# A four-layer graph network on one core: the block loop's address table packed four to a word

## The chip, the cores and the metric

The kernel runs on 1 core of one Trainium2 chip. A core has a matrix engine (TensorE, PE in the profile), a vector engine (VectorE, DVE), a scalar engine (ScalarE, ACT), GpSimd (POOL) and a sync engine (SyncE, SP) that issues DMAs. Each engine has its own stream of instructions; they meet only at semaphores. The profile writes PEld for TensorE's weight loads, and DVEq for the part of DVE's stream that its queue handles by itself: register operations, register loads, semaphore waits, branches. The metric is the device time of one execution in microseconds, the median of the runs; lower is better.

## What is computed

Four graph layers follow one another over 1250 nodes of 512 features and 21250 edges; each normalizes x, applies a layer and adds the result to x. Cut to what matters here:

```
h = relu(layernorm(x)); x = x + L0(h, src, dst, deg)             # mean over neighbours, two linear maps, layernorm
h = relu(layernorm(x)); x = x + L1(h, edges, edge_weight)        # two graph convolutions with D^-1/2 W D^-1/2
h = relu(layernorm(x)); x = x + L2(h, edges, edge_attr)          # a message per edge, summed by node, then a GRU
h = relu(layernorm(x)); x = x + L3(h, edge_weight1, src, dst)    # segment_sum(h[src] * w1, dst) @ W.T + b
```

Layers 0, 1 and 3 sum over edges with different weights. The kernel doesn't gather rows for them; it builds three dense matrices over node pairs once (edge counts, sums of edge_weight, sums of edge_weight1) and multiplies by these.

## The kernel before, in words

The 1250 nodes are ten tiles of 128, so a node-by-node matrix has 10 × 10 = 100 cells of 128 × 128. Three such matrices lie side by side in `arena` (`matrices`, L133). The stages are: sort the edges by cell and, a second time, by destination tile (up to about 290 us, GpSimd scatters each edge's row to DRAM); meanwhile transpose and fold weights and compute the first linear maps; build the matrices (about 295 to 526 us); degrees, layers 0 and 1; the messages of layer 2 in a second long loop; the GRU; layer 3.

**Building the matrices.** After the sort, edges lie in 272 chunks (CELL_CHUNKS) of 128 edges, and all edges of a chunk belong to one cell. For each chunk: ScalarE makes the one-hot of the sources (`one_hot_sources`, L855, two chunks at a time), DVE the one-hot of the destinations (`hot`, L1657), GpSimd multiplies that by the two edge weights (`weights_turn`, L756, two chunks at a time, with an edge-row scatter of layer 2 in between), TensorE multiplies the one-hots into a 128 × 384 block in PSUM (`build_blocks`, L1183, four banks in turn), and DVE adds this block to the chunk's cell in the three matrices (`add_block`, L1669). The one-hots lie in a ring of eight (TURN), so DVE makes the one-hot of chunk k + 8 after it has added chunk k.

**Which cell a chunk belongs to** is known only on the chip. TensorE puts three tables of 128 numbers into a PSUM bank (the job "tables", L1176 to L1181); DVE copies 272 of them as integers to `places_at` on one partition (L1629: each is 128 × the cell's number, the column where it begins), and behind them the 92 places of the second loop (L1630). `table_values` (L1662) loads numbers of this table into registers of DVE; `add_block` uses such a register as the column of its output.

**The order on DVE.** It is as written. `turn` (L1677) is 16 chunks: one load of 16 registers, and then for each chunk an addition and a one-hot. The first turn and the last are written out with constant indices; the 15 between them are a loop on the chip (`Fori`, L1692), whose indices are computed by register operations. Each addition waits until TensorE has finished the block (`block_done`, L1672, then the register operation at L1675) and until the addition before it has finished (`block_added`, through the helper `at_least`, L73), as two chunks may belong to the same cell. TensorE's bank is free again when the chunk four before has been added.

The second loop (`add_sums`, L1825) loads one number of the same table at a time, with the same helper at L1662; it isn't changed.

`free`, where the change puts its scratch, is the tile that later holds the sorted cell rows (`cellm`, L144); SyncE loads these at L531, after the scatters of GpSimd and after it has stored all rows of the first linear maps, which DVE computes behind the tables.

Of the kernel before, what the change touches and what calls it, by code (L numbers as in the profile page):

```python
# [27 lines left out]
I32 = mybir.dt.int32  # L28
F32R = mybir.dt.float32r
BF16 = mybir.dt.bfloat16  # L30
ALU = mybir.AluOpType
# [3 lines left out]
P = 128  # L35
N = 1250
E = 21250
D = 512
# [10 lines left out]
CELLS = NT * NT  # L49
CELL_CHUNKS = (E + CELLS * (P - 1)) // P  # L50
CELL_CHUNKS = -(-CELL_CHUNKS // 8) * 8
DST_PAIRS = -(-((E + NT * (PAIR - 1)) // PAIR) // 4) * 4
# [11 lines left out]
WIDE = 2 * GROUP  # L64
WHOLE = 3
TURN = 8
EARLY = CELL_CHUNKS // TURN // COL


def at_least(eng, semaphore, value):  # L70

    if not isinstance(value, int) or value > 0:
        eng.wait_ge(semaphore, value)  # L73
# [6 lines left out]
def build_gnn(nc, x_in, src_in, dst_in, attr_in, w_in, w1_in, w_self, w_neigh, b0, gamma0, beta0,  # L80
# [19 lines left out]
    with ExitStack() as ctx:  # L100
        def sb(name, shape, dt=F32):
            return ctx.enter_context(nc.sbuf_tensor(name, shape, dt))
# [40 lines left out]
        free = sb("free", [P, 2 * D + 2 * P])  # L143
# [15 lines left out]
        dinv = sb("dinv", [P, NT])  # L159
        dmask = sb("dmask", [P, NT])  # L160
        tabf = sb("tabf", [P, 4])
        places_at = sb("places_at", [1, CELL_CHUNKS + DST_PAIRS], I32)
        cell_at = places_at[:, 0:CELL_CHUNKS]
        dst_at = places_at[:, CELL_CHUNKS:]
        gidx = sb("gidx", [P, 2 * SPAN], I32)
        cring = tiles[:, 3, 0:2 * SPAN * 4].rearrange("p (a c w) -> p a c w", a=2, c=SPAN)
        pb = [ctx.enter_context(nc.psum_tensor(f"pb{n}", [P, 512], F32)) for n in range(8)]
# [72 lines left out]
        def ohd(k, n):  # L240

            return ohd_a[:, k:k + n] if k < 4 else ohd_b[:, k - 4:k - 4 + n]
# [206 lines left out]
        def dve_bank(job):  # L449
            return pb[4 + V[job] % 4]  # L450
# [17 lines left out]
        def _(sp):  # L468
# [79 lines left out]
            def edge_turn(i, last):  # L548
                for q in range(2):
                    for k in range(4 * q, 4 * q + 4):  # L550
                        sp.wait_ge(e_scattered[k], 16 * i)
                    if not last or q == 0:
                        sp.dma_start(ering[:, 4 * q:4 * q + 4, 0:DE],
                                     edge_v[:, bass.ds(COL * i + 4 * q, 4), :]).then_inc(e_loaded[q], 16)
                    else:
                        k = JV - COL * i
                        sp.dma_start(ering[:, 4:k, 0:DE], edge_v[:, COL * i + 4:JV, :]).then_inc(e_loaded[q], 16)
                        sp.dma_start(ering[0:REST, k, 0:DE], attr_in[JV * P:E, :]).then_inc(e_loaded[q], 16)

            for i in range(1, EARLY):  # L560
                edge_turn(i, False)
# [16 lines left out]
            for t in range(NT - 1):  # L578
                sp.dma_start(xs[:, t], x_in[t * P:(t + 1) * P, :]).then_inc(xe_loaded[t], 16)
            edge_turn(EARLY, False)  # L580
            sp.wait_ge(x_free, 2)
            sp.dma_start(xs[0:LAST, NT - 1], x_in[(NT - 1) * P:N, :]).then_inc(xe_loaded[NT - 1], 16)
            with sp.Fori(EARLY + 1, turns - 1) as i:
                edge_turn(i, False)
# [77 lines left out]
        def _(pool):  # L662
# [93 lines left out]
            def weights_turn(i, with_column=None):  # L756
                for q in range(TURN // 2):
                    pool.wait_ge(dst_hot, TURN * i + 2 * q + 2)
                    hot = ohd(2 * q, 2)
                    nc.gpsimd.tensor_tensor(hot[:, :, 1:3], hot[:, :, 0:1].to_broadcast([P, 2, 2, P]),  # L760
                                            cellm[:, bass.ds(TURN * i + 2 * q, 2), 2:4].unsqueeze(3).to_broadcast([P, 2, 2, P]),
                                            ALU.mult).then_inc(weighted, 1)
                    if q == 1 and with_column is not None:
                        scatter_column(with_column)

            def weights_and_edges(i):

                for k in range(COL):
                    if k % 4 == 0:
                        prepare_edges(i, k // 4)  # L770
                        edges_there(i, k // 4)
                    weights_turn(COL * i + k, k)

            pool.wait_ge(cells_loaded, 16)
            for i in range(EARLY):
                weights_and_edges(i)
            for i in range(COL * EARLY, CELL_CHUNKS // TURN):
                weights_turn(i)

            def scatter_edges(i, q, last=False):  # L780

                prepare_edges(i, q)
                edges_there(i, q, last)
                for k in range(4 * q, 4 * q + 4):
                    scatter_column(k)

            with pool.Fori(EARLY, turns - 1) as i:
                scatter_edges(i, 0)
# [27 lines left out]
        def _(act):  # L816
# [38 lines left out]
            def one_hot_sources():  # L855

                def turn(i):
                    for q in range(TURN // 2):
                        at_least(act, block_done, TURN * i + 2 * q - 6)
                        for k in (2 * q, 2 * q + 1):  # L860
                            ins = nc.scalar.activation(ohs[:, k], iota1[:], ACT.Abs,  # L861
                                                       bias=cellm[:, bass.ds(TURN * i + k, 1), 0:1].rearrange("p a w -> p (a w)"))
                        ins.then_inc(src_distance, 1)
                        act.wait_ge(src_distance, TURN // 2 * i + q + 1)
                        two = ohs[:, 2 * q:2 * q + 2].rearrange("p c s -> p (c s)")
                        nc.scalar.activation(two, two, ACT.Relu, bias=1.0, scale=-1.0).then_inc(src_hot, 1)  # L866
# [581 lines left out]
        def _(dve):  # L1448
            chain = [0]

            def link(ins):

                chain[0] += 1
                ins.then_inc(step, 1)
                dve.wait_ge(step, chain[0])

            vts, vtt, vstt = nc.vector.tensor_scalar, nc.vector.tensor_tensor, nc.vector.scalar_tensor_tensor
# [19 lines left out]
            for q in range(len(O_PARTS) - 1):  # L1477
                c = slice(SPAN * O_PARTS[q], min(SPAN * O_PARTS[q + 1], J))
                n = c.stop - c.start
# [34 lines left out]
            for n in range(len(BATCHES) - 1):  # L1514
                c = slice(SPAN * BATCHES[n], min(SPAN * BATCHES[n + 1], J))
                for span in range(BATCHES[n], BATCHES[n + 1]):
                    k = min(SPAN, J - SPAN * span)
# [108 lines left out]
            norm0(1)  # L1626
            b = dve_bank("tables")
            dve.wait_ge(for_dve, V["tables"] + 1)
            link(nc.vector.tensor_copy(cell_at, b[0:1, 0:CELL_CHUNKS]))  # L1629
            nc.vector.tensor_copy(dst_at, b[0:1, 3 * P:3 * P + DST_PAIRS]).then_inc(dve_read, 1)  # L1630
            dve.wait_ge(dve_read, V["tables"] + 1)
            dve.wait_ge(vec_loaded, 48)
# [24 lines left out]
            def hot(i, k):  # L1657

                vtt(ohd(k % TURN, 1)[:, :, 0], counting.unsqueeze(1),  # L1659
                    cellm[:, bass.ds(2 * TURN * i + k, 1), 1:2].to_broadcast([P, 1, P]), ALU.is_equal).then_inc(dst_hot, 1)  # L1660

            def table_values(table, last):  # L1662

                _, values = nc.values_load_multi_w_load_instructions(
                    table, engines=[mybir.EngineType.DVE], min_val=0, max_val=last,
                    skip_runtime_bounds_check_because="the table's entries are counts, cut to the last place by a minimum")
                return values

            def add_block(i, k, at):  # L1669

                n = 2 * TURN * i + k
                dve.wait_ge(block_done, n + 1)  # L1672
                at_least(dve, block_added, n)
                cell = matrices[:, :, bass.ds(at, P)]
                vtt(cell, pb[k % 4][:, 0:3 * P].rearrange("p (m d) -> p m d", m=3), cell, ALU.add).then_inc(block_added, 1)  # L1675

            def turn(i, last):  # L1677
                at = table_values(cell_at[0:1, bass.ds(2 * TURN * i, 2 * TURN)], (CELLS - 1) * P)
                for k in range(2 * TURN):
                    add_block(i, k, at[k])  # L1680
                    if not last or k < TURN:
                        hot(i, k + TURN)

            counting = pb[4][:, 0:P]
            link(nc.vector.tensor_copy(counting, iota1[:]))
# [2 lines left out]
            turns = CELL_CHUNKS // (2 * TURN)  # L1688
            for k in range(TURN):
                hot(0, k)  # L1690
            turn(0, False)
            with dve.Fori(1, turns - 1) as i:  # L1692
                turn(i, False)
            turn(turns - 1, True)
            dve.wait_ge(block_added, CELL_CHUNKS)

            def degree(m, group):
# [147 lines left out]
            turns = DST_CHUNKS // WIDE  # L1845
# [35 lines left out]
            for t in range(NT):  # L1881
                r, z, n, m = (gates[:, k] for k in range(4))
# [97 lines left out]
```

## Time and profile before

| | us |
|---|---|
| runs, three | 1392.36, 1393.64, 1397.23 |
| median | 1393.64 |
| span of the profiled execution, first to last instruction | 1375.1 |
| DVE busy in it | 1016.7 (74%) |
| TensorE busy in it | 1233.3 (90%) |

Of the profiled execution only the span is given, not a time of its own that holds what lies around it; the median of the runs is 18.5 us above the span. Times in rows are counted from the start of the span. A row of a group of instructions gives the busy time in total, the mean of one, and the idle time of the engine in front of them with what ended it. A row of the chain of waits is one piece of it: start, length, and the engine and line that the end hung on; "issue" is time in which the profile shows nothing that was waited for. Pieces on DVE's queue are short, 20 to 100 ns; successive DVE operations overlap a little at their ends.

### The profile page before, as it was taken

The numbers are of one execution on the slowest core, as the hardware profiler recorded it, in microseconds if no ns is written. First come the engines' busy times: TensorE is split into PE (matmuls) and PEld (weight loads), VectorE is DVE, ScalarE is ACT, GpSimd is POOL, SyncE is SP. The second block draws the span as 40 slices with busy tenths as digits, with TensorE's granted clock in tenths as the row PEclk, the third lists the DMA queues.
The fourth block names the chain that finished last, engine by engine and source line by source line (L and its number), as shares of the span: only waits on it lengthen the run. The fifth ranks groups of instructions, "written<-read, shape, count | busy, mean of one in ns | idle before, by whom it ended". The sixth has DMA issues, their size and how long they took to land.

```text
span 1375.1 us, 20029 instructions
## 1 busy us (share of the span) xinstructions
PE 1233.3 (90%) x4504; PEld 751.2 (55%) x4504; DVE 1016.7 (74%) x1944; ACT 579.8 (42%) x1470; POOL 704.1 (51%) x827
## 2 busy tenths in 40 slices
PE   4867989338989889999999989999999899998998
PEld 2533444113333334456876745555555588886787
DVE  9698355138989989853358689999999899888543
ACT  0211221036666660122001168888888833334211
POOL 0577777767877771676677456666666200000000
PEclk9998999769999999999999999999999999999999
DMA  8851521130000006434222677777777300002231
GB/s 331 314 193 64 179 74 63 55 112 18 25 17 19 17 8 267 134 113 144 88 82 90 220 227 230 239 235 236 238 228 242 78 0 1 0 1 88 77 96 37
DMA packets 87257, 167.93 MB, mean 122 GB/s; under 512 B 16124, under 2 KB 44670, under 8 KB 84644
## 3 DMA queue, kind: packets, MB, share of 16 engines
q1 hardware_dynamic: 59588, 102.72, 22.2%
q0 software_dynamic: 25472, 59.97, 14.0%
q10 hardware_dynamic: 2144, 4.59, 1.2%
q8 instruction: 27, 0.44, 0.1%
q14 instruction: 26, 0.21, 0.0%
HBM read 115.97 MB, written 51.25 MB: 122 GB/s over the span
## 4 chain that ended last, share of the span: by engine, by line
PE 56%; issue 14%; POOL 10%; DVE 10%; DMA 5%; DVEq 2%; POOLq 1%; ACT 1%; SPq 0%; ACTq 0%
PE pb L1324 10%; POOL cell_rows L707 9%; PE pb L1224 6%; PE pb L1216 6%; PE pb L1419 5%; PE pb L1392 4%; PE pb L1393 4%; PE pb L1394 4%; PE pb L1338 3%; DVE arena L1675 3%; DMA cell_rows<-tiles,gidx 2%; PE pb L1340 2%; PE pb L1341 2%; PE pb L1190 2%; PE pb L1108 2%
## 5 line engine op out<-in xcount | busy, mean ns | idle before, releaser
L753 POOL DMA_INDIRECT dst_rows<-ering,gidx x168 | 169.4, 1008 | 103.1 <-issue 73.9
L707 POOL DMA_INDIRECT cell_rows<-tiles,gidx x168 | 169.3, 1008 | 68.0 <-issue 40.3
L1324 PE MATMUL pb<-arena 128*128 128x512 f32 x368 | 190.8, 602 | 2.3 <-ACT arena L975 2.3
L1675 DVE TENSOR_TENSOR arena<-pb,arena 128x384 f32 x272 | 151.8, 558 | 25.7 <-PE pb L1190 23.4
L1190 PE MATMUL pb<-arena 128*128 128x384 f32 x272 | 104.9, 512 | 43.8 <-POOL arena L760 43.8
L861 ACT ACTIVATE arena<-iota,free 128x128 f32<-128x128 f32 x272 | 94.3, 393 | 110.2 <-PE pb L1190 68.8
L806 POOL DMA_INDIRECT arena<-p_rows,arena x96 | 98.9, 1030 | 68.8 <-issue 26.7
L1816 DVE TENSOR_TENSOR arena<-pb,arena 128x512 f32<-128x512 f32 x184 | 122.0, 682 | 7.6 <-DMA arena<-p_rows,arena 5.3
L1190 PE MATMUL pb<-tiles,arena 128*128 128x384 f32 x272 | 102.4, 504 | 20.1 <-DVE arena L1675 18.3
L806 POOL DMA_INDIRECT arena<-p_rows,ws x88 | 91.4, 1038 | 44.5 <-issue 24.1
L1340 PE MATMUL pb<-high,low 128*128 128x512 f32 x138 | 108.0, 783 | 2.2 <-DVE arena L1831 1.7
L1823 DVE SCALAR_TENSOR_TENSOR low<-arena,high 128x512 fp32r<-128x512 f32 x138 | 94.9, 687 | 12.2 <-ACT high L982 10.8
L1190 PEld LDWEIGHTS pb<-arena 128*128 128x128 f32 x272 | 44.8, 192 | 103.8 <-ACT arena L866 81.7
L1393 PE MATMUL pb<-gru_low,high 128*128 128x512 f32 x240 | 93.5, 390 | 0.0
L760 POOL TENSOR_TENSOR arena<-arena,free 128x512 f32<-128x512 f32 x68 | 70.9, 1043 | 43.6 <-DVE arena L1659 41.6
L1108 PE MATMUL pb<-ws,tiles 128*128 128x512 f32 x200 | 89.2, 593 | 1.9 <-ACT tiles L820 1.9
L1216 PE MATMUL pb<-arena 128*128 128x256 f32 x400 | 88.2, 380 | 2.0 <-DVE arena L1755 1.4
L982 ACT ACTIVATE high<-arena 128x512 fp32r<-128x512 f32 x138 | 84.9, 615 | 7.1 <-DVE arena L1816 7.0
L1190 PEld LDWEIGHTS pb<-tiles,arena 128*128 128x128 f32 x272 | 44.3, 188 | 78.0 <-issue 38.2
L1216 PEld LDWEIGHTS pb<-arena 128*128 128x128 f32 x400 | 75.8, 190 | 16.0 <-issue 3.3
L1419 PE MATMUL pb<-parts 128*128 128x512 f32 x300 | 72.3, 399 | 5.9 <-DVE parts L1879 4.2
L824 ACT ACTIVATE one_rstd<-one_rstd 128x1 f32<-128x1 f32 x50 | 10.1, 203 | 153.2 <-DVE one_rstd L1607 89.5
(306 smaller groups left out, 2583.3 us busy)
## 6 DMA issues: line engine op xcount, KB each, us to landing
dst_rows<-arena SPq DMA_DIRECT2D x6, 2046.0 KB, 17.5
ering<-in_edge_attr_dram SPq DMA_DIRECT2D x41, 256.0 KB, 3.0
arena<-adj SPq DMA_DIRECT2D x10, 640.0 KB, 4.0
arena<-dst_rows SPq DMA_DIRECT2D x24, 264.0 KB, 4.2
arena<-wt_gru SPq DMA_DIRECT2D x48, 128.0 KB, 3.9
ws<-dst_rows SPq DMA_DIRECT2D x22, 264.0 KB, 4.2
arena<-in_x_dram SPq DMA_DIRECT2D x18, 256.0 KB, 9.3
arena<-in_L_gnn_W_hh_dram SPq DMA_DIRECT2D x3, 1024.0 KB, 20.0
```

Of the source, the lines that this page charges most:

```text
L707: nc.gpsimd.indirect_dma_start(cell_rows[:, :], bass.IndirectOffsetOnAxis(gidx[:, SPAN * a + k:SPAN * a + k + 1], 0), cring[:, a, k], None ...
L753: nc.gpsimd.indirect_dma_start(dst_rows[:, :], bass.IndirectOffsetOnAxis(gidx[:, k:k + 1], 0), ering[:, k, :], None).then_inc(e_scattered[ ...
L806: nc.gpsimd.indirect_dma_start(rows[:, k % GROUP, :], None, p_rows[:, :], bass.IndirectOffsetOnAxis(edge_rows(k).bitcast(I32)[:, 0, DE:DE ...
L1108: ins = nc.tensor.matmul(b[:, 0:wide], x[:, k], w[:, k], start=m == 0, stop=m == n - 1)
L1190: nc.tensor.matmul(pb[k % 4][:, 0:3 * P], ohs[:, k], ohd(k, 1).rearrange("p a m d -> p (a m d)"), start=True, stop=True).then_inc(block_do ...
L1216: ins = nc.tensor.matmul(b[:, 0:wide], blocks_of[:, s], rows_of[:, s, 0:wide], start=s == 0, stop=s == NT - 1)
L1324: nc.tensor.matmul(e_bank(k)[:], erowT[:, k % 4], w1e_sb, start=True, stop=True).then_inc(edge_mm, 1)
L1340: nc.tensor.matmul(sums, hot, high[:, k % 4], start=k % 2 == 0, stop=False)
L1393: nc.tensor.matmul(bank[:], parts[0][:, k], low_w, start=False, stop=False)
L1419: ins = nc.tensor.matmul(b[:], a3[:, t % 2, left, k], h3[:, right, k], start=first and k == rows_of[0] and left + right == 0, stop=last an ...
L1675: vtt(cell, pb[k % 4][:, 0:3 * P].rearrange("p (m d) -> p m d", m=3), cell, ALU.add).then_inc(block_added, 1)
L1816: vtt(row, e_bank(k)[:], row, ALU.add).then_inc(msg_added, 1)
```

## The change

The table of cell numbers becomes four to a word. Four cell numbers c0 to c3 of neighbouring chunks, each below 128, are put in one 28-bit word: c0 in the low seven bits, then c1, c2, c3. DVE makes the words right after the tables come: a copy of the 272 numbers to `free`, two fused multiply-adds and a multiplication in floating point on every fourth column, two conversions to integers, and an OR. The table has 68 words in place of 272.

In the loop the load of 16 registers at the head of a turn is gone. At every fourth chunk one word is loaded into one register; this load stands after the previous chunk's addition and before its one-hot. The one-hots and additions keep their order among each other (a turn now begins with the one-hot that was the last of the turn before). Before each addition two register operations take the chunk's number out of the word: a mask and a shift to the left for the first of four, a shift to the right and a mask for the others. Two registers take turns.

```diff
+PACK = 4
+FIELD = 7
-        places_at = sb("places_at", [1, CELL_CHUNKS + DST_PAIRS], I32)
-        cell_at = places_at[:, 0:CELL_CHUNKS]
-        dst_at = places_at[:, CELL_CHUNKS:]
+        places_at = sb("places_at", [1, CELL_CHUNKS // PACK + DST_PAIRS], I32)
+        cells_at = places_at[:, 0:CELL_CHUNKS // PACK]
+        dst_at = places_at[:, CELL_CHUNKS // PACK:]
...
-            link(nc.vector.tensor_copy(cell_at, b[0:1, 0:CELL_CHUNKS]))
+            four = free[0:1, 0:CELL_CHUNKS].rearrange("p (w k) -> p w k", k=PACK)
+            top = free[0:1, CELL_CHUNKS:CELL_CHUNKS + CELL_CHUNKS // PACK]
+            top_i = free[0:1, CELL_CHUNKS + D:CELL_CHUNKS + D + CELL_CHUNKS // PACK].bitcast(I32)
+            link(nc.vector.tensor_copy(free[0:1, 0:CELL_CHUNKS], b[0:1, 0:CELL_CHUNKS]))
+            vts(top, four[:, :, 3], float(1 << 2 * FIELD), None, ALU.mult)
+            link(vstt(four[:, :, 1], four[:, :, 2], float(1 << FIELD), four[:, :, 1], ALU.mult, ALU.add))
+            link(vstt(four[:, :, 1], four[:, :, 0], 1.0 / (1 << FIELD), four[:, :, 1], ALU.mult, ALU.add))
+            nc.vector.tensor_copy(top_i, top)
+            link(nc.vector.tensor_copy(cells_at, four[:, :, 1]))
+            link(vtt(cells_at, cells_at, top_i, ALU.bitwise_or))
...
-            def turn(i, last):
-                at = table_values(cell_at[0:1, bass.ds(2 * TURN * i, 2 * TURN)], (CELLS - 1) * P)
+            at_regs = [nc.vector.alloc_register(f"block_at{n}") for n in range(2)]
+
+            def cell_place(word, k):
+
+                reg, field = at_regs[k % 2], k % PACK
+                if field == 0:
+                    nc.vector.reg_alu(reg, word, P - 1, ALU.bitwise_and)
+                    nc.vector.reg_alu(reg, reg, FIELD, ALU.logical_shift_left)
+                else:
+                    nc.vector.reg_alu(reg, word, (field - 1) * FIELD, ALU.logical_shift_right)
+                    nc.vector.reg_alu(reg, reg, (P - 1) << FIELD, ALU.bitwise_and)
+                return nc.vector.snap(reg, min_val=0, max_val=(CELLS - 1) * P)
+
+            def turn(i, first, last):
                 for k in range(2 * TURN):
-                    add_block(i, k, at[k])
-                    if not last or k < TURN:
-                        hot(i, k + TURN)
+                    if k % PACK == 0:
+                        word = table_values(cells_at[0:1, bass.ds(2 * TURN // PACK * i + k // PACK, 1)], (1 << 4 * FIELD) - 1)[0]
+                    if not (first and k == 0) and (not last or k <= TURN):
+                        hot(i, k - 1 + TURN)
+                    at = cell_place(word, k)
+                    add_block(i, k, at)
...
-            turn(0, False)
+            turn(0, True, False)
             with dve.Fori(1, turns - 1) as i:
-                turn(i, False)
-            turn(turns - 1, True)
+                turn(i, False, False)
+            turn(turns - 1, False, True)
```

## Rows read from the trace of the kernel before

**Rows 1.** The page: span, and each engine's busy time, share and instructions.

```profile
span 1375.1 us, 20029 instructions
PE 1233.3 (90%) x4504; PEld 751.2 (55%) x4504; DVE 1016.7 (74%) x1944; ACT 579.8 (42%) x1470; POOL 704.1 (51%) x827
```

**Rows 2.** Stretches: length; busy PE, PEld, DVE, ACT, POOL (instructions); clock; DMA share; GB/s.

```profile
338.93:352.34 13.41, 12.11 (x33) 5.13 (x33) 12.06 (x33) 8.88 (x25) 10.53 (x13) 1.00 0.10 29
...
526.30:545.00 18.70, 18.69 (x40) 8.23 (x41) 18.42 (x26) 0.00 (x0) 0.00 (x0) 0.91 0.96 382
```

**Rows 3.** Chain of waits, border of two looped turns: start, length, end's cause.

```profile
338.27 0.11 DVE arena L1675
...
338.45 0.04 DVEq L1692
...
338.93 1.10 DVEq L1664
...
340.06 0.04 DVEq L1672
...
340.15 0.02 DVEq L73
...
340.31 0.11 DVE arena L1675
...
341.07 0.11 DVE arena L1675
```

**Rows 4.** Chain of waits, last additions of the loop, without one-hots.

```profile
524.18 0.57 DVE arena L1675
...
524.78 0.02 DVEq L73
...
524.94 0.57 DVE arena L1675
...
526.27 0.04 issue
526.31 19.13 PE pb L1224 x40
```

**Rows 5.** Timeline of DVE where the loop is entered and left.

```profile
311.66 0.56 DVE L1675 TENSOR_TENSOR arena<-pb,arena 128x384 f32 x1
...
313.36 0.56 DVE L1675 TENSOR_TENSOR arena<-pb,arena 128x384 f32 x1 [0.95 <-PE pb L1190]
...
512.67 0.56 DVE L1675 TENSOR_TENSOR arena<-pb,arena 128x384 f32 x1
...
514.33 0.56 DVE L1675 TENSOR_TENSOR arena<-pb,arena 128x384 f32 x1 [0.90 <-PE pb L1190]
```

**Rows 6.** Groups by line on DVE, 120 to 300 us.

```profile
L1659 DVE TENSOR_TENSOR arena<-pb,free 128x128 f32<-128x128 f32 x5 | 1.2, 282 | 33.0 <-DMA free<-cell_rows 33.0
...
L1629 DVE CAST places_at<-pb 1x272 int32<-1x272 f32 x1 | 0.4, 429 | 3.9 <-PE pb L1181 3.9
```

**Rows 7.** Chain of waits, end of the sort.

```profile
288.07 0.97 POOL cell_rows L707
...
291.66 3.44 DMA free<-cell_rows
```

**Rows 8.** Line 1664 in the message loop, 800 to 1090 us: ns min/median/max.

```profile
L1664 DVEq TENSOR_LOAD <-places_at x92: 299/305/320, 809.7 to 1085.3; - x92
L1664 DVEq FUSED_REGOPS  x80: 57/57/86, 831.3 to 1074.3; - x80
```

**Rows 9.** Register operations of DVE's queue, by line, in the block loop.

```profile
L1672 DVEq ALU_OP  x105: 40/40/52, 313.1 to 505.3; - x105
...
L1659 DVEq FUSED_REGOPS  x240: 86/86/94, 313.4 to 512.7; - x120
...
L1675 DVEq FUSED_REGOPS  x272: 46/46/53, 299.2 to 525.6; - x136
```

**Rows 10.** Line 1664 in the block loop, 290 to 530 us.

```profile
L1664 DVEq TENSOR_LOAD <-places_at x17: 1097/1099/1382, 295.5 to 513.0; - x17
```

## The prediction

> **What bounds the kernel now.** I read the page first: the span is 1375.1 us and the vector engine (DVE) is 74% busy [rows 1], an average over stages that says little. The change touches two places, the read of the address tables (L1629) and the loop that adds 272 cell blocks (L1657 to L1694), so I asked for the busy times by stretch [rows 2]. In the repeating turn of that loop, 338.93 to 352.34 us, the stretch is 13.41 us; TensorE is busy 12.11, DVE 12.06, GpSimd 10.53 and ScalarE 8.88. Two engines are nearly full, so busy time doesn't name the limit. The chain of waits does [rows 3]: from 338.27 on it stays on DVE and its queue, and never leaves to another engine.
>
> The reader is to see the beat in it. An ordinary chunk is 340.31 to 341.07: 0.76 us from addition to addition. The tail of the loop has no one-hots any more, and its additions still stand 524.18 to 524.94, again 0.76 [rows 4]. So the one-hot (L1659) is free; the beat is the addition, 0.57 us, its semaphore, which the wait (L73) sees 0.03 later at 524.78, and 0.16 more for that wait, the register operation (L1675) and the issue. Once per turn the beat is broken: the additions at 338.27 and 340.31 are 2.04 apart, 1.28 more than 0.76, and what lies between is the load of 16 registers, 1.10 us [rows 3]. DVE's queue can issue nothing while it loads. 16 × 0.76 + 1.28 = 13.4 is the turn's length, so DVE's queue bounds the stage, and 1.28 us a turn is all there is to win. The timeline shows the two turns with other borders: 311.66 to 313.36, 1.70 us (0.94 lost), where the loop is entered, and 512.67 to 514.33, 1.66 us (0.90 lost), where it is left [rows 5]. These rows name TensorE for the gap; it had been done, and the chain shows the load. The first turn loses nothing: its load runs beside the first one-hots while TensorE hasn't a block yet.
>
> **The change, part by part.** I make a ledger for DVE's queue, counted from the start of the addition before.
>
> The packing adds about seven small DVE operations on one partition at L1629. The nearest row is the copy of 272 numbers there, 0.43 us [rows 6]; seven of half that are 1.5 us, seven at 0.43 with a wait of 0.2 each 4.4 us. After its part of the stage DVE sits idle 33.0 us until the cell table lands [rows 6], and in the chain it is GpSimd's scatters, the last at 288.07, that the load of this table, from 291.66, stands behind [rows 7]. So I cost it at nothing; without that cover it would be up to 4.4 us.
>
> The load. One word takes 299 to 320 ns (median 305) in the 92 single loads of the message loop, beside running DVE operations [rows 8]; 16 words take 1.10 [rows 10]. After a load the next queue instruction follows 0.03 to 0.04 later (338.93 + 1.10 = 340.03, then 340.06 [rows 3]). I take 0.34 us of queue for a load, and 0.09 for the register operation that forms its address (57 ns [rows 8] and the gap behind it).
>
> The one-hot's issue. From 338.27 to 338.45 the queue passes 0.02 us of start, the one-hot's register operation of 86 ns and its issue [rows 3, 9]: 0.16 without the start.
>
> Shift and mask. No row of before shows them. A lone register operation takes 40 ns and the next queue instruction begins 0.09 after it (340.06 to 340.15) [rows 3, 9]. But operations that stand together already share one instruction here, 46, 57 or 86 ns long [rows 8, 9]. Shift, mask and the block counter's addition (L1672, there in only 105 chunks, 7 in each of 15 turns [rows 9]) stand together, with no engine instruction between. I take them as one of 57 to 75 ns, 0.11 us with the gap; bounds are 0.09 (one lone operation) and 0.35 (four lone ones, a copy of the register among them).
>
> Chunks without a load: the queue reaches the wait for the previous addition at about 0.18 + 0.11, or 0.53 at the upper bound, and the addition's semaphore comes at about 0.60. Hidden either way; 12 of 16 chunks cost nothing.
>
> Chunks 4, 8 and 12 of a looped turn: 0.02 + 0.09 (address) + 0.34 (load) + 0.16 (one-hot) + 0.11 (shift and mask) + 0.16 (wait, register operation, issue) = 0.88 to 0.89, against 0.76: **0.13 lost** each, about 0.135 unrounded. "Behind an addition" hides most of the load and not all, because the one-hot's issue and the unpacking stand behind it in the same queue. 15 looped turns × 3 × 0.135 = 6.1 us lost.
>
> The turn's border: increment, branch and address now follow the addition directly. In before, L1692 begins at 338.45 and the load at 338.93, 0.48 later; after, 0.02 + 0.48 + 0.34 + 0.16 + 0.11 + 0.16 = 1.27, so 0.51 lost in place of 1.28: 0.77 won, 14 times, 10.8 us. On entry the load comes right behind an addition and L1692's set-up, which I put at 0.22; the same sum is then 0.99, 0.23 lost in place of 0.94: 0.71 won. On leaving, the load follows the increment and the branch, at about 0.18, and addresses are constants; 0.05 is lost in place of 0.90: 0.85 won. In the first and last turn the loads at chunks 4, 8 and 12 need no address operation and no operation for the one-hot: 0.02 + 0.34 + 0.04 + 0.11 is under 0.60, nothing lost.
>
> Sum: 10.8 + 0.7 + 0.85 − 6.1 = **6.3 us won**. It isn't caught by another engine: a turn becomes about 13.05 us against GpSimd's 10.53 busy. Nor given back at once: when the last addition ends, at 526.27, TensorE takes over at 526.31 and stays busy, 18.69 of the next 18.70 us [rows 2, 4], so what follows moves forward as a whole. The profiled span would be 1375.1 − 6.3 = 1368.8. Only the span of that execution is given; the runs' median, 1393.64, lies 18.5 above it, and I carry the difference over unchanged: 1393.64 − 6.3 = **1387.3 us**, 0.45% less.
>
> The Trainium skill, "DMA: Bandwidth & Descriptors", section "Latency and other measured facts", speaks against the change: it gives a `tensor_load` a floor of about 600 ns and advises unrolling four times to spread it. The trace disagrees: 92 loads took 299 to 320 ns. By the page's floor, 0.295 more on each of 45 + 14 + 1 loads, an estimate from that page, the change would come out 11.4 us slower, at 1405.
>
> **The rivals.**
> *Unpacking is several instructions (slower side).* Place: between the one-hot's issue and the wait, on 60 loaded chunks. Each 0.01 us above 0.11 costs 0.6 us, so the gain is gone at 0.11 + 6.3/60 = 0.21 us. Three lone operations where the counter is there and two where it isn't (0.26 and 0.17) give about 1394, no change. A register copy in addition is 0.09 × 60 = 5.2 more: 1399, slower. Against it: shared instructions all through DVE's queue. 0.12 together, of it a third for the slower end.
> *A load held up by the addition beside it (slower).* The one load that ran beside a burst of DVE work, at 295.5, took 1382 ns where its like took 1099 [rows 10]: 283 more. On the 45 loads behind an addition that is 12.7 us: 1387.3 + 12.7 = 1400. Against it: single loads also ran beside DVE operations, none over 320 ns. 0.06. The page's 600 ns floor would hurt in the same place; I give it 0.01 of this, for no load here shows it.
> *The queue runs on under a load.* Then only the branch is left at a border: about 10 us more won, 1377. Against it: L1672 comes at 340.06, after the load's end at 340.03 [rows 3], though it doesn't use the loaded numbers. 0.03.
> *Won here, lost behind.* A DMA or GpSimd's remaining scatters set the next start: 1393.6. Against it: TensorE starts 0.04 after the last addition. 0.05.
>
> **How the numbers follow.** The forecast has 0.74. Its own range, with unpacking between 0.09 and 0.15 us and 1.5 us of spread between runs, is 1385 to 1391. The range for 8 in 10 takes in the unshared unpacking and the gain lost behind: 1385.0 to 1395.0; 0.17 to 0.2 is left out. A measurement can tell about 0.3%, 4.2 us, from no change. The forecast is past that by only 2 us: of its 0.74 I put 0.54 beyond and 0.20 within, and the overlapping load adds 0.03 to faster. Within also get 0.08 of the unshared unpacking and 0.05 lost behind. Slower: 0.04 + 0.06. Faster 0.57, same 0.33, slower 0.10; as the unpacking has no row of its own, I move 0.02 from same to slower.
>
> **What would show it.** Right: in the chain of waits of the changed kernel, looped turns of 13.0 to 13.1 us in place of 13.41; four loads a turn of about 305 ns; additions 0.76 apart except 0.89 at chunks 4, 8 and 12 and 1.27 at the border; the last addition some 6 us earlier. Wrong: a shift-and-mask step that takes more than 0.21 us, loads over 320 ns, chunks without a load over 0.76, or a later first addition (the packing not covered).

## The result, and the profile after

The change makes the kernel slower. In seven runs of each the kernel before took 1394.03 us (1390.22 to 1397.98) and the changed one 1400.18 (1398.26 to 1403.29): a ratio of 1.0045 with a 95% interval of 1.0028 to 1.0061, or 6.2 us more (3.9 to 8.5 by the interval). Forecast were 6.3 us less. Ratios and medians, here and below, leave out executions more than 1.5% above the fastest of their kernel.

The page of the changed kernel, its span, beside [rows 1]:

```profile
span 1398.4 us, 20774 instructions
```

This span lies 23.3 us above that of before, far more than the runs differ, so the spans can't be compared as they stand. A part that the change doesn't touch shows why. These are the groups of one line of each kernel: first the additions of the block loop, then the gathers of the later message loop, before and after (count, ns min/median/max, first and last start):

```profile
L1675 DVE TENSOR_TENSOR arena<-pb,arena x272: 557/558/559, 299.3 to 525.7; 128x384 f32 x136
...
L806 POOL DMA_INDIRECT arena<-p_rows,arena x96: 947/1030/1437, 797.4 to 1078.0; - x96
```

```profile
L1686 DVE TENSOR_TENSOR arena<-pb,arena x272: 556/558/559, 299.9 to 531.9; 128x384 f32 x136
...
L808 POOL DMA_INDIRECT arena<-p_rows,arena x96: 947/953/1476, 805.0 to 1100.3; - x96
```

The message loop took 280.6 us in the one profiled execution of before and 295.3 after. In the nine profiles of the experiments, the unchanged kernel's second one among them, it took 294.5 to 304.8. So that execution of before was a short one there, and 14.7 of the 23.3 us is this. The block loop, from its first addition to its last, took 226.4 us before and 232.0 after: **5.6 us more**, which agrees with the 6.2 of the runs. So I compare kernels by the ratio of their runs and by the length of this loop.

The stretch of one looped turn, beside [rows 2] (columns as there):

```profile
327.99:341.78 13.79, 12.17 (x33) 5.04 (x32) 12.46 (x33) 8.88 (x24) 10.38 (x11) 1.00 0.03 10
```

A turn takes 13.79 us, where 13.41 stood before and 13.05 was forecast. No engine became the bound: each is as busy as it was, within 0.4 us, and the granted clock is 1.00 as before. Where the time lies is seen between additions. The timeline of DVE in this turn, chunks 4 and 8:

```profile
330.29 0.56 DVE L1686 TENSOR_TENSOR arena<-pb,arena 128x384 f32 x1
331.32 0.56 DVE L1686 TENSOR_TENSOR arena<-pb,arena 128x384 f32 x1
...
333.62 0.56 DVE L1686 TENSOR_TENSOR arena<-pb,arena 128x384 f32 x1
334.62 0.56 DVE L1686 TENSOR_TENSOR arena<-pb,arena 128x384 f32 x1
```

1.03 and 1.00 us, not 0.89. Chunk 12, an unloaded chunk and the border come from the chain of waits of the same turn, beside [rows 3] (start, length, what):

```profile
336.91 0.09 DVE arena L1686
...
337.37 0.08 DVEq L1670
337.45 0.17 issue
337.62 0.06 DVE arena L1670
...
338.03 0.11 DVE arena L1686
...
339.56 0.10 DVE arena L1686
339.74 0.04 DVEq L1697
...
339.81 0.04 DVEq L1698
...
339.89 0.04 DVEq L1699
...
340.23 0.05 DVEq L1686
...
340.33 0.07 DVE arena L1686
...
340.84 0.31 DVEq L1675
...
341.19 0.10 DVEq L1670
341.28 0.05 issue
341.33 0.07 DVE tiles L1670
...
341.43 0.12 DVEq L1695
...
341.61 0.02 DVEq L75
...
341.78 0.57 DVE arena L1686
```

Three things are to be seen. In the unloaded chunk (339.56 to 340.33, 0.77) the right shift (L1697), the mask (L1698) and the copy of the register (L1699) stand apart, one every 0.07 to 0.08; they are done at 339.93, 0.30 before the addition's own register operation may run, so they cost nothing. At the border the load takes 0.31, as forecast, and behind the one-hot the unpacking holds the queue until the wait at L75: 341.33 to 341.61 is 0.28, 0.25 without the one-hot's start. At chunk 12 the piece between the one-hot's register operation and the one-hot, 337.45 to 337.62, is 0.17; at the border it is 0.05 (341.28 to 341.33).

The groups of the queue's operations, beside [rows 8 to 10] (ns min/median/max):

```profile
L1675 DVEq TENSOR_LOAD <-places_at x67: 300/305/321, 303.2 to 528.8; - x67
...
L1694 DVEq ALU_OP  x67: 40/40/45, 303.6 to 529.2; - x67
...
L1695 DVEq FUSED_REGOPS  x67: 96/96/125, 303.7 to 529.2; - x67
...
L1697 DVEq ALU_OP  x204: 45/45/52, 299.9 to 531.2; - x102
...
L1698 DVEq ALU_OP  x204: 45/45/50, 300.0 to 531.2; - x102
...
L1699 DVEq MOVE  x144: 36/36/49, 300.1 to 531.3; - x144
...
L1686 DVEq FUSED_REGOPS  x272: 46/53/53, 299.8 to 531.8; - x136
```

The loads are the 305 ns of the forecast, beside running additions and behind them. The unpacking isn't one operation. For the first of four, mask (L1694) is alone, and the left shift shares one operation (L1695) with the copy that `snap` makes and with the block counter where that is due: 96 ns, or 125. For the other three, the right shift (L1697) and the mask (L1698) are alone, and so are 144 of the 204 copies (L1699); the other 60 stand in shared operations of 51 ns. Why the left shift shares an operation and the right shift doesn't, no run shows.

### The profile page after: what moved, and what is told of

Same layout as the page of the kernel before. It is cut to its first block, busy times and chain, and to the rows that moved or that the text cites. A ratio compares the mean times of both kernels' runs of the same rounds, so it can differ in the third digit from the quotient of the medians.

```text
span 1398.4 us, 20774 instructions
## 1 busy us (share of the span) xinstructions
PE 1250.8 (89%) x4504; PEld 749.9 (54%) x4504; DVE 1023.0 (73%) x1950; ACT 575.3 (41%) x1470; POOL 709.3 (51%) x827
## 4 chain that ended last, share of the span: by engine, by line
PE 63%; issue 12%; POOL 11%; DVE 8%; DVEq 3%; DMA 1%; ACT 1%; POOLq 1%; ACTq 0%; SPq 0%
PE pb L1326 11%; POOL cell_rows L709 10%; PE pb L1226 6%; PE pb L1218 6%; PE pb L1192 6%; PE pb L1421 5%; PE pb L1394 4%; PE pb L1395 4%; PE pb L1396 4%; PE pb L1340 3%; DVE arena L1686 3%; PE pb L1342 2%; PE pb L1343 2%; PE pb L1319 2%; PE pb L1110 2%
## 5 line engine op out<-in xcount | busy, mean ns | idle before, releaser
L709 POOL DMA_INDIRECT cell_rows<-tiles,gidx x168 | 165.9, 988 | 68.0 <-issue 45.5
L1342 PE MATMUL pb<-high,low 128*128 128x512 f32 x138 | 98.9, 717 | 2.0 <-DVE arena L1857 1.5
L1192 PEld LDWEIGHTS pb<-arena 128*128 128x128 f32 x272 | 44.4, 192 | 88.2 <-ACT arena L868 65.1
L1218 PEld LDWEIGHTS pb<-arena 128*128 128x128 f32 x400 | 75.8, 190 | 16.1 <-issue 3.3
L1326 PEld LDWEIGHTS pb<-arena 128*128 128x128 f32 x368 | 56.0, 191 | 43.5 <-issue 19.6
```

The source lines that it names most:

```text
L709: nc.gpsimd.indirect_dma_start(cell_rows[:, :], bass.IndirectOffsetOnAxis(gidx[:, SPAN * a + k:SPAN * a + k + 1], 0), cring[:, a, k], None ...
L1192: nc.tensor.matmul(pb[k % 4][:, 0:3 * P], ohs[:, k], ohd(k, 1).rearrange("p a m d -> p (a m d)"), start=True, stop=True).then_inc(block_do ...
L1218: ins = nc.tensor.matmul(b[:, 0:wide], blocks_of[:, s], rows_of[:, s, 0:wide], start=s == 0, stop=s == NT - 1)
L1326: nc.tensor.matmul(e_bank(k)[:], erowT[:, k % 4], w1e_sb, start=True, stop=True).then_inc(edge_mm, 1)
L1342: nc.tensor.matmul(sums, hot, high[:, k % 4], start=k % 2 == 0, stop=False)
```

## The experiments

Three theories of the 11.9 us between forecast and result. **Q**: the unpacking is several operations of the queue, and costs where it stands behind a load, nowhere else. **L**: a load that runs beside an addition, or its address, costs more than the load itself. **P**: the packing delays the loop. A fourth came up at chunk 12: a stall that belongs to a place in the instruction stream.

The kernels ran in three groups on three chips. On the first two all runs were longer (the kernel before took 1419.4 and 1429.9 us there), on the third 1394.8. Their profiles show where: on the first two chips the first addition comes at 316 to 337 us, on the third at 299.8 to 299.9. Ratios are always to the kernel before on the same chip.

**The kernel before, unchanged.** It tells how a second profile stands to the first.

> The kernel before, unchanged, against itself, with a profile of its own. Every theory: ratio 1.000 within 0.3%; block loop 226.4 us from first to last addition as in the first profile. What it is for: the profiled executions of before and after differ by 23 us of span, of which the block loop has only 5.6; if the message loop behind it differs from execution to execution of one kernel, this profile shows another length of it than the 280 us or so of the first, with the same block loop.

Measured: ratio 0.9976 [0.9940, 1.0013]; block loop 226.3 us (first profile 226.4), message loop 301.6 (280.6). The loop that the change touches is the steady one.

**Packed order, no unpacking.** The changed kernel's order with four loads of one word a turn, but from the unpacked table, and with nothing taken out of the word. It leaves out the places of three chunks in four: all four add into the cell of the first.

```diff
-                        word = table_values(cells_at[0:1, bass.ds(2 * TURN // PACK * i + k // PACK, 1)], (1 << 4 * FIELD) - 1)[0]
+                        at = table_values(cell_at[0:1, bass.ds(2 * TURN * i + k, 1)], (CELLS - 1) * P)[0]
...
-                    at = cell_place(word, k)
```

> The changed order and its four one-word loads a turn, from a table of 272 plain numbers, without shift and mask: all four chunks of a group are added to the cell of the first of them, so three of four blocks go to a wrong cell; the time is that of loads without unpacking. Theory Q (shift, mask and copy are separate instructions, 0.22 to 0.25 us at each loaded chunk, and are what I mis-sized): loaded chunks 0.78 to 0.87, border about 1.29, turn 12.8, loop about 216, time 1384 (0.7% below before). Theory L (loads behind an addition cost more than their 0.34; unpacking is free): loop stays near 231, time 1399. Theory P (the time comes from outside the loop: the packing or later stages): loop as in Q, but the time no better than 1390.

The timeline of its additions, around chunk 4 and around the border:

```profile
391.12 0.55 DVE L1677 TENSOR_TENSOR arena<-pb,arena 128x384 f32 x1
391.97 0.56 DVE L1677 TENSOR_TENSOR arena<-pb,arena 128x384 f32 x1
...
399.49 0.55 DVE L1677 TENSOR_TENSOR arena<-pb,arena 128x384 f32 x1
400.73 0.56 DVE L1677 TENSOR_TENSOR arena<-pb,arena 128x384 f32 x1
```

Measured: ratio 0.9814 [0.9765, 0.9863], loop 197.0 us. Loaded chunks take 0.85, 0.77 and 0.76, the border 1.24. With the loads as they are, that is what the forecast's ledger gives without unpacking: 0.78, or 0.87 where one register operation, the block counter's, stands in front of the wait, and 1.16 to 1.29. So L falls. Against the changed kernel, chunk 4 is 0.18 shorter, chunk 8 0.24, the border 0.21: that is the unpacking, in those places. The loop came out 19 us below what I expected, which I hadn't foreseen: with one place for four chunks the register operation in front of the addition falls away in three of four, and those additions stand 0.66 apart, not 0.76. So the loop's length tells nothing here; the loaded chunks and the border do, for each has its place computed anew.

**The unpacking alone.** The kernel before with its load of 16 registers, plus a shift by 0, a mask and the copy in front of each addition.

```diff
-                    add_block(i, k, at[k])
+                    add_block(i, k, cell_place(at[k], k))
```

> The kernel before with its 16-register load, and a shift by zero, a mask and a copy in front of each of the 272 additions. Theory Q: in 15 of 16 chunks these stand in the time in which the queue waits for the addition and cost nothing; the one behind the load pays 0.22 to 0.25, so a turn is 13.65, the loop 230 and the time 3.5 us above before. If unpacking cost something in every chunk: 272 times that, 0.05 each would be 13.6 us. Theory L: no change, loop 226.4.

The timeline of its additions, at a border:

```profile
382.97 0.56 DVE L1675 TENSOR_TENSOR arena<-pb,arena 128x384 f32 x1
383.73 0.56 DVE L1675 TENSOR_TENSOR arena<-pb,arena 128x384 f32 x1
385.95 0.56 DVE L1675 TENSOR_TENSOR arena<-pb,arena 128x384 f32 x1 [1.46 <-PE pb L1190]
```

Measured: unloaded chunks keep 0.76, the border grows from 2.04 to 2.22. Loop 230.3 us, 3.9 more than before; ratio 1.0007 [0.9971, 1.0042], which can't tell 3.9 us from nothing on that chip. The 272 unpackings cost where one stands directly behind a load, 0.18 at each of the 14 borders between looped turns and 0.30 and 0.22 at the first and the last; the rest of the 3.9 is single steps of the first two turns and the last. That is Q, seen from the other side, a little smaller than the 0.22 to 0.25 that I expected.

**Four loads of four registers.** The kernel before with its load cut in four, one in front of each fourth chunk and in the order of the changed kernel, nothing packed.

```diff
-                at = table_values(cell_at[0:1, bass.ds(2 * TURN * i, 2 * TURN)], (CELLS - 1) * P)
...
+                    if k % PACK == 0:
+                        at = table_values(cell_at[0:1, bass.ds(2 * TURN * i + k, PACK)], (CELLS - 1) * P)
```

> The changed order, four loads a turn, but each of four registers from a table of plain numbers, so nothing is packed or unpacked. A load of four is about 0.46 us by 1.10 for sixteen and 0.305 for one. Theory Q: loaded chunks 0.94 to 1.02, border 1.45, turn 13.4, loop 225 to 226, time as before within 0.3%. Theory L: more than before, as each of four loads is longer than in the changed kernel: loop 240, time 1407.

The group of its loads:

```profile
L1666 DVEq TENSOR_LOAD <-places_at x68: 340/345/599, 321.6 to 544.0; - x68
```

Measured: ratio 0.9960 [0.9925, 0.9995], loop 222.0 us, 4.4 less than before and 3 less than I expected, for four registers load in 345 ns, not 460: 40 more than one. Chunk 4 takes 0.89, chunks 8 and 12 take 0.82, the border 1.38 to 1.43. So spreading the load over the turn, the half of the change that the forecast relied on, does win time; and a load needs no packing to be short. Again no sign of L. Chunk 3, which has no load, takes 0.87 in every looped turn but the first; more on that below.

**The packing alone.** The kernel before with the seven packing operations, whose words nobody reads.

> The kernel before with the seven packing operations added behind the tables, their words unused; the loop as before. Theory Q: hidden in DVE's 33 us of idle time: loop 226.4, time as before within 0.3%. Theory P (the packing's cover is gone): 2 to 4.4 us above before.

Measured: ratio 0.9995 [0.9958, 1.0031], loop 227.0 us, 0.6 more than in the first profile of before: 0.2 in one longer step of the first turn and 0.4 in the loop's last step; the borders stay 2.04. So the loop itself doesn't pay. Whether the loop starts later this run can't tell: the interval leaves room for the 2 to 4.4 us of P, and the 33 us of idle time that I expected to hide the packing aren't in its profile. The one-hots follow DVE's own work at once (groups by line on DVE, 325 to 340 us, as [rows 6]):

```profile
L1671 DVE TENSOR_TENSOR arena<-pb,free 128x128 f32<-128x128 f32 x7 | 1.7, 282 | 0.0
```

There DVE's last fill ahead of the loop had waited 6.9 us for the DMA of `ys`, the stored rows of the first linear maps. The changed kernel's own profile settles it for that execution (the same view, 120 to 300 us):

```profile
L1670 DVE TENSOR_TENSOR arena<-pb,free 128x128 f32<-128x128 f32 x4 | 0.9, 284 | 6.3 <-DMA free<-cell_rows 6.3
```

Right before its first one-hot DVE sits idle for 6.3 us until the cell table lands, and for 12.9 us in its second profile (below); the packing takes 1.8 us, from 207.1 on. So it is hidden there, and P falls as an account of the loss. The first addition begins at 299.9, and at 299.3 before; the last of GpSimd's scatters, on which the table hangs, is later by the same 0.6 (288.70, and 288.07 before). On the chips of the first two groups, where the loop starts later, up to some 4 us stay open.

**Code moved by 40 instructions.** The changed kernel with 40 small fills of tiles that are written later anyway, ahead of the loop. Nothing in the loop changes but its place in the stream.

```diff
+            for tile in (invc, dinv, dmask, rstd):
+                for t in range(NT):
+                    nc.vector.memset(tile[:, t:t + 1], 0.0)
```

> The changed kernel with 40 small memsets in DVE's idle time ahead of the loop, so that the loop's instructions lie 40 places further in the program. In the changed kernel chunk 12 takes 0.115 more than chunks 4 and 8 in every looped turn, and its stall in the first and second turn lies about 128 instructions apart. Theory F (a fixed border in the instruction stream, crossed once a turn): the stall leaves chunk 12, falls into an unloaded chunk and is hidden there; chunk 12 at 1.00, loop 229.5 to 230. Rival (something in chunk 12's own code): stall stays at chunk 12, loop 232.

The timeline at chunk 12 of a looped turn:

```profile
388.25 0.56 DVE L1689 TENSOR_TENSOR arena<-pb,arena 128x384 f32 x1
389.25 0.56 DVE L1689 TENSOR_TENSOR arena<-pb,arena 128x384 f32 x1
```

Chunk 12 takes 1.00 like chunk 8, not 1.12; chunk 4 (1.03) and the border (1.45) are as they were. Loop 230.9 us, 1.1 less than the changed kernel's, where 2 to 2.5 less was expected: single steps of the first turn and the last are longer here (1.13 at chunk 6, 1.21 at chunk 8); ratio 1.0016 [0.9974, 1.0057], too coarse for that. The stall at chunk 12 is a matter of where the code lies and not of what chunk 12 does. Where it went isn't settled: in the first pass through the loop chunk 7, which has no load, takes 0.94 instead of 0.77, and in later passes nothing shows, which fits a stall of 0.12 inside the slack that an unloaded chunk has.

**No copy.** The changed kernel with a register of its own for each place, so that `snap` needn't copy it.

```diff
-                reg, field = at_regs[k % 2], k % PACK
+                reg, field = nc.vector.alloc_register(f"block_at{next(count_at)}"), k % PACK
...
-                return nc.vector.snap(reg, min_val=0, max_val=(CELLS - 1) * P)
+                return nc.vector.snap(reg, donate=True, min_val=0, max_val=(CELLS - 1) * P)
```

> The changed kernel with a fresh register for each unpacked place, so that no copy of it is made. Theory Q: at loaded chunks the shared instruction of shift, copy and counter (125 or 96 ns) loses a member or becomes a single shift of 45: 0.03 to 0.05 less on each of 60 loaded chunks, loop 229 to 230, time 2.5 us below the changed kernel; unloaded chunks unchanged. If the copy is free: loop 232.

Its left shifts (alone, and with the block counter), and its timeline at chunks 8 and 12 and the border:

```profile
L1695 DVEq ALU_OP  x38: 45/45/50, 296.6 to 523.6; - x38
L1695 DVEq FUSED_REGOPS  x30: 67/68/70, 313.5 to 504.9; - x30
```

```profile
386.60 0.56 DVE L1686 TENSOR_TENSOR arena<-pb,arena 128x384 f32 x1
387.56 0.56 DVE L1686 TENSOR_TENSOR arena<-pb,arena 128x384 f32 x1
...
389.85 0.56 DVE L1686 TENSOR_TENSOR arena<-pb,arena 128x384 f32 x1
390.80 0.56 DVE L1686 TENSOR_TENSOR arena<-pb,arena 128x384 f32 x1
...
393.09 0.56 DVE L1686 TENSOR_TENSOR arena<-pb,arena 128x384 f32 x1
394.48 0.56 DVE L1686 TENSOR_TENSOR arena<-pb,arena 128x384 f32 x1
```

Measured: 1392.99 us, ratio 0.9987 [0.9973, 1.0002], loop 226.5 us: back at before. Chunk 4 takes 0.99, chunk 8 (the first pair above) 0.95, chunk 12 0.95, the border 1.39. The copy is worth 0.04 to 0.055 at each; chunk 12 lost 0.17, so the stall left it as well, for the shorter body moved the code. That is why the loop came out some 3 us below what I expected. The one kernel doesn't separate the two; the kernel with moved code does, for there chunk 12 without the stall and with the copy takes 1.00.

**The changed kernel once more**, beside the last one.

> The changed kernel, unchanged, for a second comparison with before on another chip, beside the run without copies. Theory Q: loop 232.0 us as in its first profile, 5.6 more than before's 226.4, and a ratio of 1.004, the same as the first time; if its 6 us lay in a part of the kernel that differs from chip to chip, the ratio is not repeated.

Measured: 1400.41 us, ratio 1.0046 [1.0029, 1.0063], loop 232.2. It repeats.

**Packed words, unpacked where there is room.** Loads in chunks 3, 7, 11 and 14, which unpack nothing; two places unpacked in chunks 2, 6, 10, 12 and 13; the first place of the next turn taken out in chunk 15 and carried over the border in a register; no copies but that one.

```diff
+            LOADS = {3: 1, 7: 2, 11: 3, 14: 4}
+            UNPACK = {1: [1], 2: [2, 3], 4: [4], 5: [5], 6: [6, 7], 8: [8], 9: [9], 10: [10, 11], 12: [12, 13], 13: [14, 15]}
...
+                    if k == 2 * TURN - 1 and not last:
+                        unpack(carried, 0)
+                    if k == 0:
+                        at[0] = nc.vector.snap(carried, min_val=0, max_val=(CELLS - 1) * P)
```

> The same packed words, loads and unpacking as the changed kernel, but placed by the ledger: no copy (a fresh register for each place), each load (chunks 3, 7, 11 and 14) in a chunk that unpacks nothing, two places unpacked in chunks 2, 6, 10, 12 and 13, and the first place of the next turn unpacked in chunk 15 and carried over the border. Theory Q (an instruction of DVE's queue costs only what goes beyond the 0.57 us before the wait): loaded chunks 0.78 to 0.87, border 0.95 to 1.0, all others 0.76, turn 12.6, loop 212 to 214, time 13 us (0.9%) below before. If unpacking and loads cost their own time wherever they stand: loop 232 as in the changed kernel, time 6 us above before.

The timeline of its additions, from chunk 15 of one turn to chunk 0 of the next, and at the load in chunk 7:

```profile
392.77 0.56 DVE L1686 TENSOR_TENSOR arena<-pb,arena 128x384 f32 x1
393.69 0.56 DVE L1686 TENSOR_TENSOR arena<-pb,arena 128x384 f32 x1
...
398.38 0.56 DVE L1686 TENSOR_TENSOR arena<-pb,arena 128x384 f32 x1
399.19 0.56 DVE L1686 TENSOR_TENSOR arena<-pb,arena 128x384 f32 x1
```

Measured: ratio 0.9894 [0.9822, 0.9966], loop 215.7 us, 10.7 less than before and 16.3 less than the changed kernel, but 2 to 4 above what I expected. The border takes 0.91, loaded chunks 0.80 to 0.90, a turn 12.73 us. By its ratio to before, this version beats both kernels. Part of that is the copies; the kernel without copies (226.5) is 10.8 us longer, and from it this one differs in the main by where loads and unpacking stand (it also has one copy a turn, and a stall at chunk 13 of which more below). The same words win more than the change lost, once they are loaded and taken apart elsewhere. Its remaining loss is in chunk 3 (0.90), in chunk 13 (0.88, though chunks 2, 6, 10 and 12 unpack as much in 0.76) and at the border.

## Why the prediction was wrong

**The step that failed is "Shift and mask".** I took the operations that stand together as one of 57 to 75 ns, 0.11 us, because such groups share an instruction in the rows of before. Measured from the one-hot's issue to the wait it is 0.25 at chunk 4, 0.22 at chunk 8 and 0.25 at the border: two operations, one of which holds the copy too. That is above the break-even of 0.21 that I had worked out, so the rival "Unpacking is several instructions", to which I gave 0.12, is what happened, in the form with the copy, which had a third of that. That its 1399 lies near the measured 1400.2 is partly luck: it put about 0.30 on the step, 4 us too much, and lacked the stall and the longer register operation that follow here. The bounds of that term, 0.09 to 0.35, held; I chose in them by the wrong row. The nearest row was not a group of index operations but the lone 40 ns of L1672 [rows 9].

Term by term, per looped turn (forecast, measured): chunk 4 0.89, 1.03; chunk 8 0.89, 1.00; chunk 12 0.89, 1.12; border 1.27, 1.45; twelve unloaded chunks 0.758, 0.765 each. The chunks make +0.14 + 0.11 + 0.22 + 0.085 = 0.55 us a turn, 8.3 over 15 turns, and the border 0.18, 2.5 over 14. Entry (1.17 for 0.99) and exit (0.97 for 0.81) add 0.34, and the stall in the first turn and, beyond the 0.115, in the first looped one 0.6. That is 11.8 of the 11.9 from the forecast loop (226.4 − 6.3 = 220.1) to the measured 232.0. Of it:

- Unpacking: at the four loaded places the step is 0.11 to 0.14 longer than the 0.11 of the forecast, about 0.49 a turn, **7.4 us**. It alone turns the forecast 6.3 won into a loss.
- The stall at chunk 12, a term that I didn't have: 0.115 × 15 and the 0.6 of the first two turns, **2.3 us**.
- Unloaded chunks, which I costed at nothing: the unpacking is hidden as I said. But the register operation of the addition is 53 ns long where it was 46, and it stands on the path: 0.007 × 12 × 15 = **1.3 us**. In the kernel without copies both lengths occur in one turn, and its unloaded chunks stand 0.758 apart where the operation takes 46 ns and 0.765 where it takes 53.
- The rest, 0.9, is mostly pieces of the border that are each 0.01 longer than in the ledger, 0.04 at each.

What held: the loads (305 ns beside additions; the first, ahead of the loop, is the only long one, 548), so "A load held up by the addition" fell. The Trainium skill, "DMA: Bandwidth & Descriptors", section "Latency and other measured facts", gives a `tensor_load` some 600 ns at least, and says of unrolling by four that the compiler does it by default, not that one should; 67 loads of 300 to 321 ns in this trace disagree. The address operation (65 ns, 0.10 us with the gap) was nearly right, and the queue doesn't run on under a load. The packing cost nothing in the changed kernel's two profiles, but the 33.0 us that I took for its cover were that one execution's: 6.3 and 12.9 there, and none right before the loop in the seven profiles of the other two chips. "Won here, lost behind" can't be judged from a gain that wasn't made, but the runs' 6.2 agree with the 5.6 us that the loop lost.

One reading of mine was wrong without harm to the sum: "the runs' median lies 18.5 above" the span. The changed kernel's profiled execution has both, 1400.18 and a span of 1398.4, so only 1.8 us lie around a span; the rest of the 18.5 is mainly the short message loop in that one execution of before.

## What to carry to other kernels

Price each register operation of a queue as its own instruction, here 36 to 45 ns and one every 0.07 us, until a trace of that very pair shows it shared, and look for hidden ones such as the copy of a register that is handed on. Then place them: here the same operations cost 0.22 to 0.25 us behind a load and nothing behind an addition, and placing loads and unpacking apart made 10.8 us of difference. Don't take idle time as cover from one execution: DVE's idle time right before the loop was 33 us in one execution and none in seven others. And compare a profiled execution's span only with its own time, or by a stretch that a second profile of the same kernel repeats.

## What the runs showed that I had not expected

- **A load's time isn't in proportion.** One register 305 ns, four 345, sixteen 1099 [rows 10]. Four registers in one load are nearly free, sixteen are not.
- **A stall at a place in the code.** 0.115 us in each pass and about 0.24 more in the first pass through the loop, at chunk 12 of the changed kernel (1.36 in the first looped turn, 1.12 in all others). It left chunk 12 when 40 instructions were put ahead of the loop. The kernel with four registers a load has the same pair at chunk 3, which loads nothing (1.11, then 0.87), and the scheduled one at chunk 13 (1.12, then 0.88). That these are one thing is argued from the like sizes; only the move was tried.
- **The message loop** took 280.6 and 301.6 us in two profiles of one kernel, while the block loop agreed within 0.1 us.
